# z's adapter by pairs of batches, and the first dense chunk with z's high part first

## What was changed

The columns of the down adapter's A are laid out with all high parts first (batch by batch) and then all low parts, so that TD's four quarters are: high, batches 0 and 1; high, batches 2 and 3; low, batches 0 and 1; low, batches 2 and 3. In tdT the rows of a quarter belong to a pair of batches, and the 128 columns of each batch are scaled with a column `of_pair` that is 0.5 in this batch's rows and 0 in the other's. A_down's low part has a quarter of its own in tdT, written by two VectorE products that weren't there before. B_down is stacked for a pair of batches (loaded with 16 rows a piece, 32 DMAs of 32 KB in place of 32 of 64 KB, in two trips rather than four; split in two trips rather than four). z's adapter is two matmuls of 256 columns for each chunk m in place of four of 128, and runs pair by pair over Z[0..2]. The first dense chunk takes both products with z's high part for all four outputs, which wait for the high part alone, and then the four with its low part.

```diff
--- before.py
+++ after.py
@@ -31,7 +31,10 @@
 CONST_CHUNKS = 11
 BASE_AT, EB_AT, AW_AT, KERNEL_AT = 0, HC, HC + 1, HC + 3
 FIRST_PART, FIRST_BD, FIRST_FOLD = 2, 5, 6
-RANKS_AT, BIAS_AT, LO_AT, SMALL = 2 * B, 2 * B + R_HALF, 2 * B + R_HALF + 2 * HC, 2 * B + R_HALF + 2 * HC + 1
+BD_PER_TRIP = 2
+RANKS_AT, BIAS_AT = 2 * B, 2 * B + R_HALF
+LO_AT = BIAS_AT + 2 * HC
+OF_PAIR_AT, SMALL = LO_AT + 1, LO_AT + 3
 STACK = 4 * RANK
 LORA_SCALE = 0.5
 EXPERT_SCALE = 2.0
@@ -107,7 +110,7 @@
         raw_gu = sb("gu_raw", [P, 2, 1024])
         raw_wd = sb("wd_raw", [P, 2, 512])
         raw_ad = sb("ad_raw", [P, NB, FT * RANK])
-        ad_hl = sb("ad_hl", [P, 2, NB, 2, RANK], F32R)
+        ad_hl = sb("ad_hl", [P, 2, 2, NB, RANK], F32R)
         c_hl = sb("const_hl", [P, 2, CONST_CHUNKS * 512], F32R)
         ring = sb("ring", [P, 2, 2048])
         raw_part = ring[:, :, :].rearrange("p s n -> p (s n)")
@@ -117,13 +120,15 @@
         g_raw, rank_raw = small[:, 0:2 * B], small[:, RANKS_AT:RANKS_AT + R_HALF]
         bias = small[:, BIAS_AT:BIAS_AT + 2 * HC].rearrange("p (n c) -> p n c", c=HC)
         lo_row = small[:, LO_AT:LO_AT + 1]
+        of_pair = small[:, OF_PAIR_AT:OF_PAIR_AT + 2]
         g_full = ring[:, 1, 1024:1280]
         eff32 = sb("eff", [P, 2, 512])
         gm = sb("gate_hl", [P, 2, 2, P], F32R)
         xt = sb("x_res", [P, HC, TOK])
         raw_c = xt[:, 2:4, :]
         stage = sb("stage", [P, NB, 512])
-        bd_fin = sb("bd_stack", [P, NB, 512], F32R)
+        raw_bd = stage[:, 0:NB // 2, :]
+        bd_fin = sb("bd_stack", [P, NB // 2, 512], F32R)
 
         tT = [sb("t_gate", [P, TOK], F32R), sb("t_up", [P, TOK], F32R)]
         tdT = sb("t_down", [P, TOK], F32R)
@@ -286,9 +291,11 @@
 
             def load_bd(adapter, trip):
 
-                part = row(trip - 1)
-                for b in range(NB):
-                    sp.dma_start(stage[:, b, part], b_d[bass.ds(adapter[b], 1), :, part].rearrange("o p n -> (o p) n")).then_inc(bd_in, 16)
+                for n in range(BD_PER_TRIP * trip, BD_PER_TRIP * (trip + 1)):
+                    for b in range(NB):
+                        at = n * 2 * RANK + b % 2 * RANK
+                        sp.dma_start(raw_bd[at:at + RANK, b // 2, :],
+                                     b_d[bass.ds(adapter[b], 1)].rearrange("o r n -> (o r) n")).then_inc(bd_in, 16)
 
             def load_l1(h, n, expert):
 
@@ -371,9 +378,9 @@
                             load_own(0)
                     elif t < 2 + HC:
                         store(h - 1, t - 2)
-                    if FIRST_BD <= t < FIRST_BD + HC:
+                    if FIRST_BD <= t < FIRST_BD + 4 // BD_PER_TRIP:
                         sp.wait_ge(pe_ytr, NB * h)
-                        load_bd(adapter, t - FIRST_BD + 1)
+                        load_bd(adapter, t - FIRST_BD)
                     if t == FT - 2:
                         load_l1(h, 0, expert)
                 if h == 0:
@@ -422,7 +429,7 @@
 
             def split_wd(t, f, s):
                 pool.wait_ge(wd_hi, t + 1)
-                sub(ad_hl[:, s, :, LO, :], raw_ad[:, :, f * RANK:(f + 1) * RANK], ad_hl[:, s, :, HI, :])
+                sub(ad_hl[:, s, LO, :, :], raw_ad[:, :, f * RANK:(f + 1) * RANK], ad_hl[:, s, HI, :, :])
                 sub(wd_tile(s, LO), raw_wd[:, s, :], wd_tile(s, HI)).then_inc(wd_lo, 1)
 
             def split_const(f, s):
@@ -497,7 +504,7 @@
 
             def split_wd(f, s, trip):
                 act_e.wait_ge(wd_in[s], 16 * trip)
-                rnd(ad_hl[:, s, :, HI, :], raw_ad[:, :, f * RANK:(f + 1) * RANK])
+                rnd(ad_hl[:, s, HI, :, :], raw_ad[:, :, f * RANK:(f + 1) * RANK])
                 rnd(wd_tile(s, HI), raw_wd[:, s, :]).then_inc(wd_hi, 1)
 
             def split_const(f):
@@ -548,10 +555,9 @@
                         rnd(own_block(tT[g], q, HI), own_tokens(X, q, g), LORA_SCALE).then_inc(t_hi, 1)
                 act_e.wait_ge(ad_in, 16 * NB * (h + 1))
 
-                def split_bd(i):
-                    part = row(i - 1)
-                    act_e.wait_ge(bd_in, i * (16 * NB) + 16 * NB * HC * h)
-                    rnd(bd_fin[:, :, part], stage[:, :, part]).then_inc(bd_hi, 1)
+                def split_bd(pair):
+                    act_e.wait_ge(bd_in, 16 * 4 * NB * (h + 1))
+                    rnd(bd_fin[:, pair, :], raw_bd[:, pair, :]).then_inc(bd_hi, 1)
 
                 def step(t):
 
@@ -595,8 +601,8 @@
                         rnd(sa_stack[0:3 * L0_RANK, :], xt[0:3 * L0_RANK, 1, :]).then_inc(sh_hi, 1)
                     if h == 0 and t >= KERNEL_AT:
                         split_const(t)
-                    if FIRST_BD < t <= FIRST_BD + HC:
-                        split_bd(t - FIRST_BD)
+                    if FT - 4 <= t < FT - 2:
+                        split_bd(t - FT + 4)
                     if t == FT - 2:
                         if h == 0:
                             act_e.wait_ge(eff_ps, PARTS)
@@ -618,7 +624,8 @@
 
                 act_e.wait_ge(pe_td, h + 1)
                 for b in range(NB):
-                    rnd(tdT[quarter(0), row(b)], TD[quarter(b), row(b)], LORA_SCALE).then_inc(td_hi, 1)
+                    pair = quarter(b // 2)
+                    rnd(tdT[quarter(0), row(b)], TD[pair, row(b)], of_pair[pair, b % 2:b % 2 + 1]).then_inc(td_hi, 1)
                 act_e.wait_ge(td_hi, (NB + 1) * h + NB)
                 rnd(tdT[quarter(2), :], f32(tdT[quarter(0), :])).then_inc(td_hi, 1)
 
@@ -743,10 +750,9 @@
                     dve.wait_ge(fold_ps, c + 1)
                     nc.vector.tensor_tensor(raw_c[:, f % 2, :], X[:, :], raw_c[:, f % 2, :], ALU.add).then_inc(fold_ok, 1)
 
-                def split_bd(i):
-                    lower, part = slice(P // 2, P), row(i - 1)
-                    dve.wait_ge(bd_hi, i + HC * h)
-                    sub(bd_fin[lower, :, part], stage[lower, :, part], bd_fin[lower, :, part]).then_inc(bd_ok, 1)
+                def split_bd(pair):
+                    dve.wait_ge(bd_hi, 2 * h + pair + 1)
+                    sub(bd_fin[quarter(2), pair, :], raw_bd[quarter(2), pair, :], bd_fin[quarter(2), pair, :]).then_inc(bd_ok, 1)
 
                 def step(t):
                     if h == 0 and FIRST_PART <= t - 1 < FIRST_PART + PARTS:
@@ -778,16 +784,25 @@
                         sub(sa_stack[quarter(2), :], xt[quarter(2), 1, :], sa_stack[quarter(2), :]).then_inc(sh_ok, 1)
                     if h == 0 and t >= KERNEL_AT:
                         fold(t - KERNEL_AT)
-                    if FIRST_BD < t <= FIRST_BD + HC:
-                        split_bd(t - FIRST_BD)
+                    if FT - 4 <= t < FT - 2:
+                        split_bd(t - FT + 4)
 
                 for t in range(FT):
                     step(t)
 
 
+                dve.wait_ge(pe_td, h + 1)
+                for k in range(NB // 2):
+                    rows_, cols = quarter(k + 2), slice(k * 2 * P, (k + 1) * 2 * P)
+                    nc.vector.tensor_tensor(tdT[quarter(3), cols].rearrange("p (q n) -> p q n", q=2),
+                                            TD[rows_, cols].rearrange("p (q n) -> p q n", q=2),
+                                            of_pair[rows_, :].unsqueeze(2).to_broadcast([2 * RANK, 2, P]),
+                                            ALU.mult).then_inc(td_ok, 1)
                 for b in range(NB):
-                    dve.wait_ge(td_hi, (NB + 1) * h + b + 1)
-                    sub(tdT[quarter(1), row(b)], TD[quarter(b), row(b)], tdT[quarter(0), row(b)], LORA_SCALE).then_inc(td_ok, 1)
+                    dve.wait_ge(td_hi, (NB + 1) * h + 2 * (b // 2) + 2)
+                    pair = quarter(b // 2)
+                    sub(tdT[quarter(1), row(b)], TD[pair, row(b)], tdT[quarter(0), row(b)],
+                        of_pair[pair, b % 2:b % 2 + 1]).then_inc(td_ok, 1)
 
                 for c in range(HC):
                     dve.wait_ge(z_hi, HC * h + c + 1)
@@ -941,7 +956,7 @@
                 te.wait_ge(act_lo, t + 1)
                 te.wait_ge(wd_lo, t + 1)
 
-                w = ad_hl[:, s, :, :, :].rearrange("p b k r -> p (b k r)")
+                w = ad_hl[:, s, :, :, :].rearrange("p k b r -> p (k b r)")
                 mm(TD[:, :], w, act_tile(s, HI), start=first)
                 return mm(TD[:, :], w, act_tile(s, LO))
 
@@ -1060,35 +1075,47 @@
                 down_adapter(t0 + FT - 1, 0).then_inc(pe_td, 1)
 
 
-                def z_adapter(m):
-                    for b in range(NB):
-                        ins = mm(Z[m][:, row(b)], bd_fin[:, b, row(m)], tdT[:, row(b)], stop=True)
-                    ins.then_inc(pe_z, 1)
+                def z_adapter(m, pairs=range(NB // 2)):
+                    for k in pairs:
+                        ins = mm(Z[m][:, pair_of(k)], bd_fin[:, k, row(m)], tdT[:, pair_of(k)], stop=True)
+                    if k:
+                        ins.then_inc(pe_z, 1)
 
                 for m in range(HC - 1):
                     down_chunk(m, 0)
```

(40 more changed lines are left out.)

## What the kernel has to compute

```python
def lora_add(base, inp, A, B):              # L0_cond; SCALE = 0.5, RANK = 16
    Ab = A[layer_idx][lora_indices]
    Bb = B[layer_idx][lora_indices]
    t = jnp.einsum('bri,bni->bnr', Ab, inp)
    return base + jnp.einsum('bor,bnr->bno', Bb, t) * SCALE
gate = lora_add(jnp.einsum('bnh,fh->bnf', x, W_gate), x, A_gate, B_gate)
up = lora_add(jnp.einsum('bnh,fh->bnf', x, W_up), x, A_up, B_up)
act = jax.nn.silu(gate) * up                # F = 1376
z = lora_add(jnp.einsum('bnf,hf->bnh', act, W_down), act, A_down, B_down)
...
x = x + (z @ kernel + bias + adapters(z))   # L0_ffn, kernel is 512 x 512
y = einsum('bsi,boi->bso', x, weight[ids])  # L1_cond
x = x + expert_layer(y)                     # L1_ffn, routed to 2 of 8 experts
```

## Where the time went without the edit

| what | us |
|---|---|
| time, median of 3 runs | 323.63 (323.59 to 324.24) |
| profiled execution, its own time | 323.09 |
| its span | 321.3 |
| TensorE matmuls busy | 316.2 (98%) |
| TensorE weight loads busy | 263.3 (82%) |
| VectorE busy | 142.1 (44%) |
| ScalarE busy | 151.1 (47%) |
| GpSimd busy | 141.6 (44%) |
| the chain that ended last, share on TensorE | 96% |

### One profiled run, no edit

How to read it: one execution, slowest core, us unless ns; L and a number is a source line. 1 busy time by engine, 2 the same in 40 slices (tenths; PEclk the granted TensorE clock), 3 DMA queues, 4 the chain that set the end, 5 groups by cost and what they waited for, 6 DMA issues and landing times.

```text
span 321.3 us, 4686 instructions
## 1 busy us (share of the span) xinstructions
PE 316.2 (98%) x1611; PEld 263.3 (82%) x1611; DVE 142.1 (44%) x244; ACT 151.1 (47%) x291; POOL 141.6 (44%) x125
## 2 busy tenths in 40 slices
PE   8999999999999999999999999999999999999995
PEld 5788888888888888889888888888888888888984
DVE  1664864565443351546865321122333214164653
ACT  4673746454555546365265532342444344536310
POOL 3657865355546747502322534434433480830000
PEclk9999999999999999999999999999999999999999
DMA  7777975866988033669503334465345512420003
GB/s 200 208 234 231 324 243 174 245 217 142 183 253 329 0 131 133 215 187 212 169 19 123 104 112 153 163 185 167 105 128 171 231 30 103 154 109 0 0 2 131
DMA packets 28727, 49.94 MB, mean 155 GB/s; under 512 B 4032, under 2 KB 16320, under 8 KB 27424
## 3 DMA queue, kind: packets, MB, share of 16 engines
q1 hardware_dynamic: 27264, 45.98, 47.0%
q10 hardware_dynamic: 1440, 3.67, 3.5%
HBM read 46.49 MB, written 3.15 MB: 154 GB/s over the span
## 4 chain that ended last, share of the span: by engine, by line
PE 96%; DMA 1%; DVE 1%; ACT 0%; issue 0%
PE ps_z L908 38%; PE ps_up L908 22%; PE ps_gate L908 22%; PE ps_x L908 6%; PE ps_td L908 6%; DMA ring<-in_xT 1%; DVE x_res L902 1%; PE ps_td L1134 0%; PE ps_gate L1134 0%; PE ps_up L1134 0%; PE ps_x L1002 0%; PE ps_x L1134 0%; ACT x_hl L473 0%; ACT L481 0%; PE ps_td L1155 0%
## 5 line engine op out<-in xcount | busy, mean ns | idle before, releaser
L417 POOL TENSOR_TENSOR gu_hl<-gu_raw,gu_hl 128x1024 fp32r<-128x1024 f32 (+1 forms) x25 | 55.2, 2208 | 48.9 <-ACT gu_hl L473 48.5
L908 PE MATMUL ps_z<-da_hl 128*128 128x512 f32 x264 | 64.4, 391 | 0.0
L908 PE MATMUL ps_up<-x_hl,gu_hl 128*128 128x512 f32 x252 | 61.5, 392 | 0.0
L908 PE MATMUL ps_gate<-x_hl,gu_hl 128*128 128x512 f32 x252 | 61.0, 391 | 0.0
L705 DVE TENSOR_TENSOR silu_act<-ps_up,silu_act 128x512 f32<-128x512 f32 x21 | 14.5, 692 | 99.6 <-PE ps_up L908 95.0
L908 PEld LDWEIGHTS ps_z<-da_hl 128*128 128x128 f32 x264 | 49.4, 188 | 10.9
L908 PEld LDWEIGHTS ps_gate<-x_hl,gu_hl 128*128 128x128 f32 x252 | 47.0, 188 | 9.7
L908 PEld LDWEIGHTS ps_up<-x_hl,gu_hl 128*128 128x128 f32 x252 | 45.9, 188 | 9.1
L514 ACT ACTIVATE silu_act<-ps_gate 128x512 f32<-128x512 f32 x21 | 12.5, 597 | 46.5 <-PE ps_gate L908 46.5
L473 ACT ACTIVATE da_hl<-silu_act 128x512 fp32r<-128x512 f32 x22 | 13.9, 632 | 39.1 <-DVE silu_act L705 39.1
L417 POOL TENSOR_TENSOR da_hl<-wd_raw,da_hl 128x512 fp32r<-128x512 f32 x22 | 28.9, 1315 | 0.0
(11 more groups left out here) (177 smaller groups left out, 454.2 us busy)
## 6 DMA issues: line engine op xcount, KB each, us to landing
gu_raw<-in_w_gu SPq DMA_DIRECT2D x21, 512.0 KB, 4.6
ring<-in_l_w SPq DMA_DIRECT2D x8, 1024.0 KB, 4.9
b_raw<-in_b_gu SPq DMA_DIRECT2D x88, 64.0 KB, 2.9
wd_raw<-in_w_d SPq DMA_DIRECT2D x22, 256.0 KB, 3.0
x_res<-in_consts SPq DMA_DIRECT2D x11, 256.0 KB, 3.3
ring<-in_lora_ab SPq DMA_DIRECT2D x4, 512.0 KB, 6.1
stage<-in_b_d SPq DMA_DIRECT2D x32, 64.0 KB, 3.1
b_own<-beff_out SPq DMA_DIRECT2D x16, 128.0 KB, 5.6
```

Source lines behind the costliest of these rows:

```text
L417: return nc.gpsimd.tensor_tensor(out_, whole, f32(hi), ALU.subtract)
L908: return nc.tensor.matmul(out_, w, m, start=start, stop=stop, skip_group_check=True)
```

## Timing with the edit

New time over old: 0.9942, so faster.

The changed kernel takes 321.89 us (median of 6 runs, 321.60 to 322.99) against 323.86 for the kernel before in the same comparison; the ratio is 0.9942, with a 95% interval of 0.9923 to 0.9962. The profiled execution took 321.67 us, its span is 319.9 us in place of 321.3.

What follows compares the result with a forecast made beforehand. TensorE, busy for 98% of the span, was taken to bound the kernel; 0.83 us less in z's adapter stretch per half makes 1.66 us, so 322.0 us was predicted, range 321.5 to 323.1.

Steps and rivals of the forecast that it cites:

- TensorE's issue bounds this stretch: Between last down projection and first dense chunk: TensorE, busy 98% of the span, bounds; less matmul issue time shortens the run.
- The price of an adapter matmul: z's adapter: matmuls of 128 columns take 0.11 us each, not bound by columns; those of 256 take 0.12.
- The sum: First adapter load to first dense load: eight of 256 columns (0.96) and three of 512 (0.69) make 1.65 us, 0.83 less.
- ScalarE's pieces of t_down: Before z's adapter: ScalarE's four t_down pieces and copy are done 1.8 us after 267.73, and that stays.
- VectorE's two products: Ahead of VectorE's four remainders: 0.4 us each, ending about 2.1 after the start, 0.3 after ScalarE; second pair doesn't wait.
- The order of the dense chunk: First dense chunk: could start near 271.25, z's first remainder ends near 271.6; eight high-part matmuls first (1.8 us) cover that.
- The strongest way to no gain: VectorE's two products and ScalarE's column scale take 0.8 us per half longer, the second pair waits; time 323.7 us.
- The loads of B_down: Moved adapter loads: half the bytes, landing trips before use; no gain counted for them.

## Afterwards

### Why the prediction was right

The prediction was 322.0 us, range 321.5 to 323.1; measured were 321.89 us, 1.97 less than the kernel before, ratio 0.9942 (0.9923 to 0.9962). **The main cause is the number of z's adapter matmuls.** Sixteen of 128 columns in each half became eight of 256, and one takes about 0.12 us of TensorE either way. With four matmuls per chunk put back and all else of the change left in, the kernel took 323.70 us against 323.54 before, and the stretch from the first adapter load to the first dense load went from 1.64 back to 2.48 us.

- **TensorE's issue bounds this stretch.** The prediction said that matmul time taken out there shortens the run. The two stretches got 0.86 and 0.84 us shorter, and everything behind them moved up: from the first dense load of the second half to the end the trace has 49.23 us before and 49.28 after.
- **The price of an adapter matmul.** The sum took 0.12 us for one of 256 columns, from the gate's adapter, and 0.11 for one of 128. Measured: the loads of the first six take 0.71 us. With the second batch of every pair left out of z's adapter, so 128 columns in each of the eight matmuls, the stretch was 1.61 us in place of 1.64, so going from 128 to 256 columns costs next to nothing. What both share is a load of 128 weight columns; 32 matmuls in the same kernel with 128 moving columns but only 64 weight columns follow each other at 0.065 us, from 128.00 to 130.09. The Trainium skill ("TensorE: Matmul & The Clock Gate", LDWEIGHTS (loading the stationary operand)) gives a weight load as the number of weight columns over 1.2 in ns, whatever the contraction is, which is 107 ns for 128 columns. By that rule, the trace agrees: twelve adapter loads follow each other at 0.111 us.
- **The sum.** 1.65 us was forecast for the stretch, 1.62 and 1.64 came. Its terms hold too, in the second half: the first six adapter matmuls took 0.71, read from their loads (forecast 0.72); from matmul start to matmul start, the three of 512 columns took 0.70 (forecast 0.69) and the last two of 256 took 0.24 (forecast 0.24). Read from load start to load start the last two groups show 0.59 and 0.34, since a load runs ahead of its matmul; that is a matter of reading and not of cost.
- **ScalarE's pieces of t_down.** The prediction said that the 1.8 us until t_down is ready stay. They grew by 0.10 us: 1.81 from 267.73 to the copy's end before, 1.91 from 267.02 after. The mask comes as a column in place of a constant, and a piece takes 350 ns in place of 270. The spacing of the pieces grew only from 0.29 to 0.30, so the four pieces end 0.09 later, 0.08 of it the longer last piece. The Trainium skill ("ScalarE: Activation LUTs", What ACT_TABLE_LOAD costs) adds about 93 ns for each pointer operand of an ACTIVATE; here it was 80 ns a piece. In the first half, the stretch from the last load for TD to the adapter got no longer (2.92 to 2.83), since TD's first piece followed the load's end by 0.46 us in place of 0.66; before, ScalarE was busy with a constant's split there, from 115.73 on for 0.63 us.
- **VectorE's two products.** Estimated at 0.4 us each, measured 0.43. VectorE finished 2.27 us after it began, where 2.1 was forecast: the four remainders, now scaled by a column too, take 0.34 us a piece in place of 0.29, a growth that the prediction had put at nothing. VectorE ended 0.36 after ScalarE, at 269.29; by the spacing of its loads TensorE reached the second pair at about 269.33 (an estimate). Its six matmuls over Z[0..2], both pairs, show no gap (six loads in 0.78 us), so the second pair didn't wait, but next to nothing was to spare.
- **The order of the dense chunk.** The prediction said that z's first low part would come 0.35 us too late for the earlier dense chunk, and that eight high-part matmuls cover it. It comes later than that: in the changed kernel it ends 0.47 us behind the first dense load (271.09 and 270.62), and with the old order in the changed kernel TensorE began the dense chunk 0.58 us later and the kernel took 323.20 us. The eight matmuls cover it well: their loads run until 272.36. The new order put into the kernel before, where nothing waits, took 323.68 against 323.54. So the order gains nothing by itself, and keeps about 1.2 us of the pairs' 1.7.
- **The strongest way to no gain**, VectorE and ScalarE taking 0.8 us more per half than said, didn't come: ScalarE took 0.10 us more, VectorE 0.17.
- **The loads of B_down.** Half the bytes and half the splits were counted as worth nothing. With both in place and four matmuls per chunk again, the kernel took 323.70 us.

What the medians give (1.97 us) and what the stretches give (1.70) differ by less than the interval, 1.2 to 2.5 us. The profiled pair differs by 1.42 us, since the profiled execution after stood for the dense adapters' operand near 41 us and reached the last load for TD in the first half 0.29 us later.

### What to carry to other kernels

Where small matmuls in a row are limited by their weight loads, price them by number, from the spacing of their loads, and join two with a zeroed mask on the moving side: doubling 128 columns to 256 cost next to nothing here, while a matmul of 512 took 0.23 us, as much as two of 256; so by these numbers joining four would have gained nothing more (an estimate, no run shows it). When a stretch gets shorter, ask at once whose result the next one waits for; here the saved time would have gone mostly into a wait for VectorE, had the products that need only the high part not been put first. For a change worth half a per cent, read the stretch in the traces: it came out the same to 0.03 us, while single executions differed by over 1 us.

### What the runs showed of the hardware that was not expected

- Two executions of nearly the same program differ by when one DMA lands: ScalarE could split the same weights 4.8 us after the DMA's issue in one and 7.4 us after it in another (at 35.23 and at 38.21), and TensorE stood for 1.99 us at a place where it does not wait at all in the former. That alone is as much as the change is worth.
- A ScalarE piece of 32x128 from PSUM scaled by a column took 350 ns where a constant scale took 270, yet such pieces follow each other at 0.30 us in place of 0.29.
- What a small matmul costs in a row follows the columns of its weights: with 128 moving columns each, 0.11 us with 128 weight columns and 0.065 with 64.
